# A decoder layer whose down projection reads float32 operands

## What was changed

The down projection reads the hidden block and the down weights as float32, in one matmul where there were three. The splits of the hidden blocks and of the down weights go, with their semaphores. The weights get a buffer of their own and one DMA of 1 MB that waits for no other buffer; the four hidden blocks of a tile get buffers of their own, where two took turns. The probabilities, whose buffer held the down weights, now wait for the splits of the attention weights that lie there.

```diff
-    store = sb("self_w_then_hidden", [P, 4, 2, EC * E], F32R)
+    store = sb("self_w", [P, 4, 2, EC * E], F32R)
+    hidden_rows = sb("hidden", [P, JOBS, HPJ * TOK], F32)
     th = [K3[S][:, b, 0:512] for b in range(2)]
-    hid = [K3[S][:, b, 512:1024] for b in range(2)]
-    h_parts = [[store[:, j, part].rearrange("p (h n) -> p h n", h=HPJ) for part in range(2)] for j in range(JOBS)]
+    hid = [hidden_rows[:, j] for j in range(JOBS)]
...
     s_late = [sem(f"late_w{i}_loaded") for i in range(2)]
-    s_fw = {n: sem(f"f_{n}_loaded") for n in ("wg", "wu", "wd0", "wd1")}
+    s_fw = {n: sem(f"f_{n}_loaded") for n in ("wg", "wu")}
+    s_wd = sem("f_wd_loaded")
     attn_names = ("wq", "wk", "wv", "wo")
...
     fw = Weights(nc, ctx, "f", {"wg": cut(Q3[0], 2048, EC, HID), "wu": cut(Q3[1], 2048, EC, HID),
-                                **{f"wd{i}": cut(late[i], 0, HID // P // 2, E) for i in range(2)}}, s_fw)
+                                }, s_fw)
+    f_wd = sb("f_wd", [P, HID // P, E], F32)
     W = {S: sw, C: cw}
...
             sp.dma_start(fw.raw[n], chunks(a[f"f_{n}"])).then_inc(s_fw[n], 16)
-        def load_ffn_down(i):
-            if i:
-                cw.wait(sp, "wq", "wo")
-            else:
-                sw.wait(sp, "wo")
-                cw.wait(sp, "wk", "wv")
-            waits_alone(sp)
-            n = HID // P // 2
-            sp.dma_start(fw.raw[f"wd{i}"], chunks(a["f_wd"])[:, i * n:(i + 1) * n]).then_inc(s_fw[f"wd{i}"], 16)
...
         load_rows(C, 1, 1)
-        for i in range(2):
-            load_ffn_down(i)
+        sp.dma_start(f_wd[:], chunks(a["f_wd"])).then_inc(s_wd, 16)
         for t in range(NT):
...
                                     ALU.pow).then_inc(L.rstd, 1)
-        def hidden_low(t, j):
-            n = JOBS * t + j
-            pool.wait_ge(f_hhi, n + 1)
-            nc.gpsimd.tensor_tensor(h_parts[j][1], hid[n % 2].rearrange("p (h n) -> p h n", h=HPJ),
-                                    h_parts[j][0].bitcast(F32), ALU.subtract).then_inc(f_hlo, 1)
...
         by_cos(3)
-        fw.split_low(pool, nc.gpsimd, "wd0")
-        fw.split_low(pool, nc.gpsimd, "wd1")
         out_bias(C, 0)
         inverse_deviation(C, 1, 0)
-        for j in range(JOBS):
-            hidden_low(0, j)
-            if j == 1:
-                inverse_deviation(C, 1, 1)
-        hidden_low(1, 0)
+        inverse_deviation(C, 1, 1)
         inverse_deviation(F, 0, 0)
-        hidden_low(1, 1)
         inverse_deviation(F, 0, 1)
-        for j in range(2, JOBS - 1):
-            hidden_low(1, j)
         inverse_deviation(F, 1, 0)
...
             if L is C and t == 0 and x == L.NX // 2:
-                fw.wait(act, f"wd{pr}")
+                if pr:
+                    cw.wait(act, "wq", "wo")
+                else:
+                    sw.wait(act, "wo")
+                    cw.wait(act, "wk", "wv")
             nc.scalar.activation(PT[pr][:, bass.ts(x, 512)], psX[k % 2][:], ACT.Exp).then_inc(L.exp, 1)
...
             nc.scalar.activation(th[n % 2], gate_bank(n)[0][:], ACT.Tanh, scale=0.5).then_inc(f_tanh, 1)
-        def hidden_high(t, j):
-            n = JOBS * t + j
-            act.wait_ge(f_hid, n + 1)
-            if t:
-                act.wait_ge(f_down, NP * (n - JOBS + 1))
-            elif j == 0:
-                act.wait_ge(S.proj, NP * NT)
-            nc.scalar.activation(h_parts[j][0], hid[n % 2].rearrange("p (h n) -> p h n", h=HPJ),
-                                 ACT.Copy).then_inc(f_hhi, 1)
...
         rot_high(3)
-        fw.split_high(act, "wd0")
-        fw.split_high(act, "wd1")
         spread_q(C, 1)
...
                 attn_high(C, 1, 1)
-            hidden_high(0, j)
         input_high(f_xtr, f_xhi, 1)
             gate_tanh(1, j)
-            hidden_high(1, j)
...
             n = JOBS * t + j
             dve.wait_ge(f_tanh, n + 1)
-            if n > 1:
-                dve.wait_ge(f_hlo, n - 1)
-            nc.vector.scalar_tensor_tensor(hid[n % 2], th[n % 2], 1.0, gate_bank(n)[0][:],
+            if n >= JOBS:
+                dve.wait_ge(f_down, NP * (n - JOBS + 1))
+            nc.vector.scalar_tensor_tensor(hid[j], th[n % 2], 1.0, gate_bank(n)[0][:],
                                            ALU.add, ALU.mult).then_inc(f_act, 1)
             dve.wait_ge(f_up, n + 1)
             dve.wait_ge(f_act, n + 1)
-            nc.vector.scalar_tensor_tensor(hid[n % 2], hid[n % 2], 0.5, gate_bank(n)[1][:],
+            nc.vector.scalar_tensor_tensor(hid[j], hid[j], 0.5, gate_bank(n)[1][:],
                                            ALU.mult, ALU.mult).then_inc(f_hid, 1)
-        def last_hidden_low():
-            dve.wait_ge(f_hhi, NT * JOBS)
-            nc.vector.tensor_tensor(h_parts[JOBS - 1][1], hid[(NT * JOBS - 1) % 2].rearrange("p (h n) -> p h n", h=HPJ),
-                                    h_parts[JOBS - 1][0].bitcast(F32), ALU.subtract).then_inc(f_hlo_last, 1)
         def angles():
...
         def down(t, j):
-            if t == NT - 1 and j == JOBS - 1:
-                pe.wait_ge(f_hlo_last, 1)
-            else:
-                pe.wait_ge(f_hlo, JOBS * t + j + 1)
+            pe.wait_ge(f_hid, JOBS * t + j + 1)
             if t == NT - 1 and j == 0:
                 pe.wait_ge(C.on, NP * NT)
                 own_bank = t == NT - 1
                 for h in range(HPJ):
-                    half, k = divmod(HPJ * j + h, HID // P // 2)
-                    wd = fw[f"wd{half}"]
-                    x = bass.ts(r, P)
-                    last = mm3(last_product(F, t, r), h_parts[j][0][:, h, x], h_parts[j][1][:, h, x],
-                               wd[0][:, k], wd[1][:, k], j == h == 0 and (own_bank or r == 0),
-                               j == JOBS - 1 and h == HPJ - 1, shared=True)
+                    last = nc.tensor.matmul(last_product(F, t, r), hid[j][:, h * TOK + r * P:h * TOK + (r + 1) * P],
+                                            f_wd[:, HPJ * j + h], start=j == h == 0 and (own_bank or r == 0),
+                                            stop=j == JOBS - 1 and h == HPJ - 1, skip_group_check=True)
                 last.then_inc(f_down, 1)
...
         fw.wait(pe, *fw.raw)
+        pe.wait_ge(s_wd, 16)
         for j in range(JOBS):
```

More of the change, by code:

```diff
@@ L275, in build @@
     f_gate, f_up, f_down = sem("f_gate"), sem("f_up"), sem("f_down")
-    f_tanh, f_act, f_hid, f_hhi, f_hlo = (sem(f"f_{n}") for n in ("tanh", "gated", "hidden", "hidden_high", "hidden_low"))
-    f_hlo_last = sem("f_last_hidden_low")
+    f_tanh, f_act, f_hid = (sem(f"f_{n}") for n in ("tanh", "gated", "hidden"))
     s_store = sem("out_stored")
@@ L1035, in _ @@
         hidden(1, 3)
-        last_hidden_low()
         add_residual(F, 1, 0)
```

## The program it belongs to

```python
def _L0_ffn_ref(x, w_gate, w_up, w_down):
    gate = jnp.einsum('bsd,hd->bsh', x, w_gate)
    up = jnp.einsum('bsd,hd->bsh', x, w_up)
    gated = jax.nn.silu(gate) * up
    return jnp.einsum('bsh,dh->bsd', gated, w_down)
x = _layernorm(x + self_attention(x))
x = _layernorm(x + cross_attention(x, ctx))
x = _layernorm(x + _L0_ffn_ref(x, w_gate, w_up, w_down))
```

## Baseline

| what | value |
|---|---|
| median of 3 runs | 172.54 us (170.46 to 172.89) |
| span of the profiled execution, slowest core | 169.2 us (cores 166.3 to 169.2) |
| TensorE matmul busy | 109.9 us, 65% |
| TensorE weight load busy | 96.5 us, 57% |
| VectorE busy | 94.0 us, 56% |
| ScalarE busy | 56.5 us, 33% |
| GpSimd busy | 53.9 us, 32% |
| chain that ended last | PE 41%, DMA 24%, DVE 14%, issue 11% |

### Profiler output for the unedited kernel

The page is one execution under the profiler, slowest core; times in us unless marked ns, Lnnn a source line. Parts: engine busy times, 40 slices in busy tenths (PEclk is TensorE's granted clock), DMA queues, the critical chain, the costliest instruction groups (busy, mean ns, idle before and its releaser), DMA issues.

```text
span 169.2 us, 3634 instructions; the slowest of 8 cores (166.3 to 169.2 us)
## 1 busy us (share of the span) xinstructions
PE 109.9 (65%) x1207; PEld 96.5 (57%) x1212; DVE 94.0 (56%) x195; ACT 56.5 (33%) x93; POOL 53.9 (32%) x63
## 2 busy tenths in 40 slices
PE   0177994001997795326063069968889999999950
PEld 0166993000665684216062057757769999999950
DVE  0316789444557778956598074345455554366352
ACT  0534061011523846420750062234441514032400
POOL 5614900059500294640309500001010444125302
PEclk9999999655589999955555555599999999999997
DMA  3893462848114868211201300000000000001101
GB/s 98 214 246 133 129 156 77 223 116 276 36 35 134 272 255 265 78 31 42 82 6 60 97 0 4 0 8 0 4 4 4 0 0 4 0 0 33 33 2 62
DMA packets 8834, 13.61 MB, mean 80 GB/s; under 512 B 1300, under 2 KB 7060, under 8 KB 8804
## 3 DMA queue, kind: packets, MB, share of 16 engines
q1 hardware_dynamic: 8592, 12.82, 25.0%
q0 software_dynamic: 224, 0.56, 1.3%
HBM read 10.67 MB, written 2.65 MB: 79 GB/s over the span
## 4 chain that ended last, share of the span: by engine, by line
PE 41%; DMA 24%; DVE 14%; issue 11%; SPq 4%; ACT 2%; POOL 1%; DVEq 1%; POOLq 0%; ACTq 0%
DMA probs<-in_s_wv 6%; DMA q<-maxima_t 5%; PE pv L1150 5%; DMA x_split_parts<-q 4%; DMA s_split_parts<-k 4%; DMA q_rows<-x_split_parts 4%; PE max_scores L1104 4%; PE chain L1050 3%; PE scores L1050 3%; PE scores L1051 3%; PE scores L1052 3%; PE max_scores L1050 3%; PE chain L1051 3%; PE max_scores L1052 3%; PE chain L1052 3%
## 5 line engine op out<-in xcount | busy, mean ns | idle before, releaser
L499 POOL TENSOR_TENSOR rstd<-rstd,minus_half 128x1 f32<-128x1 f32 x12 | 6.7, 558 | 59.8 <-DVE rstd L846 59.8
L613 ACT ACTIVATE probs<-scores 128x512 f32<-128x512 f32 x24 | 14.1, 595 | 16.6 <-PE scores L1132 16.2
L1150 PE MATMUL pv<-values,probs 128*64 128x64 f32 x384 | 18.1, 244 | 1.0 <-ACT probs L613 1.0
L1150 PEld LDWEIGHTS pv<-values,probs 128*64 128x64 f32 x384 | 15.8, 156 | 3.1 <-issue 2.7
L791 DVE TENSOR_REDUCE maxima<-max_scores 128x8 f32<-128x512 f32 x18 | 11.8, 686 | 8.9 <-PE max_scores L1104 8.9
L505 POOL TENSOR_TENSOR self_w_then_hidden<-s_k,self_w_then_hidden 128x512 fp32r<-128x512 f32 x7 | 9.0, 1291 | 13.4 <-ACT self_w_then_hidden L652 13.4
L482 POOL TENSOR_TENSOR rot<-rot,cos_sin 128x512 f32<-128x512 f32 x4 | 5.6, 1392 | 20.9 <-DMA cos_sin<-cos_sin_table 14.2
L1132 PE MATMUL scores<-q,x_k 97*64 97x256 f16 x64 | 7.7, 331 | 4.7 <-DMA q<-maxima_t 4.7
L1104 PE MATMUL max_scores<-x_k,q 96*128 96x64 f16 x96 | 6.3, 240 | 6.7 <-DVE q L783 6.7
L783 DVE TENSOR_SCALAR q<-q_rows,small_inputs 96x2048 f16<-96x2048 f16 x10 | 7.2, 766 | 5.8 <-DMA q_rows<-x_split_parts 5.1
L1104 PEld LDWEIGHTS max_scores<-x_k,q 96*128 96x128 f16 x96 | 5.3, 127 | 8.7 <-issue 8.6
(11 more groups left out here) (185 smaller groups left out, 380.3 us busy)
## 6 DMA issues: line engine op xcount, KB each, us to landing
probs<-in_late_w SPq DMA_DIRECT2D x2, 512.0 KB, 9.6
q<-in_f_wg SPq DMA_DIRECT2D x1, 1024.0 KB, 5.8
q<-in_f_wu SPq DMA_DIRECT2D x1, 1024.0 KB, 7.8
probs<-in_f_wd SPq DMA_DIRECT2D x2, 512.0 KB, 4.9
q<-in_x_T SPq DMA_DIRECT2D x2, 256.0 KB, 6.5
s_split_parts<-q SPq DMA_DIRECT2D x4, 128.0 KB
s_split_parts<-k SPq DMA_DIRECT2D x4, 128.0 KB
q_rows<-s_split_parts SPq DMA_DIRECT2D x2, 256.0 KB, 3.8
```

The costliest lines, as they stand in the source:

```text
L499: nc.gpsimd.tensor_tensor(rstd[:, t, pr:pr + 1], rstd[:, t, pr:pr + 1], minus_half[:], ALU.pow).then_inc(L.rstd, 1)
L613: nc.scalar.activation(PT[pr][:, bass.ts(x, 512)], psX[k % 2][:], ACT.Exp).then_inc(L.exp, 1)
L1150: last = nc.tensor.matmul(psO[pr][(h % 2) * SEQ:(h % 2 + 1) * SEQ, col:col + VW], PT[pr][:, bass.ts(h, SEQ)], vb(L, t)[:, pr, h * L.VS:h * ...
```

## Measured

Change in run time: +1.9%.

| what | before | after |
|---|---|---|
| median, first comparison | 171.99 us (170.46 to 172.89, 4 runs) | 175.07 us (174.43 to 176.04, 4 runs) |
| ratio | | 1.0193, 95% interval 1.0138 to 1.0248 |
| median, second comparison | 171.11 us (169.32 to 173.26, 17 runs) | 174.85 us (174.22 to 175.70, 6 runs) |
| ratio | | 1.0243, 95% interval 1.0181 to 1.0304 |
| span of the profiled execution | 169.2 us | 173.7 us (cores 169.4 to 173.7) |

The kernel became slower by some 2%, though GpSimd and ScalarE lost 19 us of work between them. Ratios, and the times given with the experiments and behind them, rest on undisturbed runs alone, those in which neither half of the chip ran longer at a lower clock; the medians of this table are over all runs.

A forecast was written before the change was run, and what follows sets the result against it. The prediction took TensorE to bound the end of the feed-forward part; dearer float32 down products add 3 us and the removed splits lie off the path, so 172.5 + 3 = 175.5 us, range 172.0 to 178.0.

The forecast's parts named there:

- The total: Whole kernel: 172.5 + 3 = 175.5 us, range 172.0 to 178.0, chance 0.55 of staying within 2%.
- What bounds the stretch: End of the feed-forward part, 133 to 160 us: TensorE sets it, busy for 26.9 of 27 us.
- The price of a float32 matmul: Down products: one 256-column float32 matmul takes 0.45 to 0.47 us against 0.36, 3 us more over 32.
- its rival: Down products: halves do not overlap, float32 is two passes, 0.24 us; ends at 168.7 us; 0.10 for over 2% faster.
- What the shorter chain gives back: Feed-forward part: without splits ahead of the down products, no more than the breaks in TensorE's work, 0.1 us.
- What is taken away lies off the path: Copies and subtractions splitting hidden blocks (ScalarE, GpSimd) and down weights: claimed off the path; last split caused no wait at 161.65.

## Looking back

### Why the prediction was right, and which of its steps were not

**The total.** The forecast was 175.5 us with a range of 172.0 to 178.0; 175.07 us was measured, 3.1 us above the 171.99 us of before. But the forecast put all of its 3 us on the float32 matmuls. The main cause has two parts of like size. The feed-forward part, from the first gate matmul to the last down record, grew from 36.0 to 37.8 us on every core, because TensorE sets its pace and a float32 matmul holds it longer than the three fp32r matmuls it replaces. And 1.4 us came up in the cross-attention, where GpSimd work that was freed to start earlier collided with VectorE: the stretch from the last rotary copy to the first maxima matmul grew from 5.2 to 6.6 us. The two make 1.8 + 1.4 = 3.2 us. The total was right because one term was too large by about as much as the other was overlooked, so its nearness is luck.

**What bounds the stretch: right.** The forecast said that TensorE, busy for 26.9 of 27 us, sets the end. With half of the float32 down products left out, the feed-forward part shrank by 6.6 us, nearly the full 16 x 0.43 us of the matmuls, and TensorE was still busy for 30.97 of 31 us.

**The price of a float32 matmul: right in kind, a little high.** It was estimated at 0.45 to 0.47 us, from 64-column value products of which two overlap in the halves of the array. Measured in a row without waits, a matmul of 256 columns takes 0.43 us, 3.6 times the fp32r step of 0.12. This decided the sign: read as two passes, the same records would have given 0.24 us and a faster kernel, which the forecast named as its rival. The Trainium skill, page "FP8 and Floating Point Precision", section "TensorE Precision Notes", states four passes through the array for true FP32. The trace agrees: at a granted clock of 1.00, the 2.4 GHz level, four times 256 columns are 0.427 us by an estimate of one column a clock cycle, and 0.431 was measured. Four fp32r steps of 0.12 us would have been 0.48 us, so the float32 matmul is cheaper than that. The excess is 32 x (0.431 - 0.359) = 2.3 us, not 3.

**What the shorter chain gives back: too low.** The forecast allowed 0.1 us, from the busy time of a stretch. The starts show more. Timeline of the kernel before, at the last down products of the first tile:

```profile
143.01 1.30 POOL L505 TENSOR_TENSOR self_w_then_hidden<-s_k,self_w_then_hidden 128x512 fp32r<-128x512 f32 x1 [2.33 <-ACT self_w_then_hidden L652]
...
144.06 0.28 PE L1052 MATMUL chain<-f_wd_hi,self_w_then_hidden 128*128 128x256 f32 x1
144.45 0.35 PE L1050 MATMUL chain<-f_wd_hi,self_w_then_hidden 128*128 128x256 f32 x1
144.65 0.28 PE L1051 MATMUL chain<-f_wd_lo,self_w_then_hidden 128*128 128x256 f32 x1
```

The matmul at 144.45 waited for GpSimd's split, which ended at 144.31. The two steps, 0.39 and 0.20 in place of 0.12, are 0.35 us lost. At 161.65, where the forecast saw no wait, the step is 0.18 and another 0.06 is lost. The records' modelled ends overlap the wait, so a busy share of nearly 100% hid most of it. In the changed kernel the hidden block is ready in time: 2.3 - 0.4 = 1.9 us is what the feed-forward part grew by to the end of its last record (1.8 us to that record's start).

**What is taken away lies off the path: wrong, and the costliest step.** The forecast held that the copies and subtractions that made the high and low parts (the splits) cost nothing on the path. That is nearly true of the splits themselves. But the two splits of the down weights, 4.64 us on GpSimd, had kept the two bias additions behind them until 93 us. Without them the additions run at 82.6 us, beside the first spreading of q on VectorE (three multiplications that lay q out for the score products), which takes 3.65 us in place of 2.08. With the additions moved early in the kernel before and nothing else changed, the stretch from the last rotary copy to the first maxima matmul took 6.6 us on all cores, and the kernel 173.72 us against 169.99 (ratio 1.0243, 1.0152 to 1.0335); with them held back in the changed kernel it took 5.0 to 5.1 us, and on one chip the kernel ran in 171.09 us against 174.76.

**How the two engines collide.** The pieces follow each other like turns at a lock. The first addition starts at 82.64, the first spreading at 83.13; the second addition's record runs from 83.86 for 1.71 us, and the second spreading's from 84.37 for 1.75 us, where one takes 0.74 alone and an addition 1.26. Each waits for the piece of the other engine that began before it. The Trainium skill, page "SBUF — State Buffer", section "Who interferes with whom", says that VectorE and GpSimd share one pair of ports, that the instruction that comes first holds it to its end while the other is fully blocked, and that a tensor_scalar in a 2-port mode takes that pair. The trace agrees: 1.57 us more for three spreadings beside two additions, and none for ScalarE. That the spreading runs in a 2-port mode is not shown by a row of its own.

Not every pair of instructions collides so. VectorE's maxima took 1.28 us for two in the kernel before, in the midst of GpSimd's splits of the down weights (88.45 to 93.09), and as long in the changed kernel with GpSimd idle:

```profile
89.50 1.28 DVE L791 TENSOR_REDUCE maxima<-max_scores 128x8 f32<-128x512 f32 x2
...
91.16 1.28 DVE L756 TENSOR_REDUCE maxima<-max_scores 128x8 f32<-128x512 f32 x2
```

**What stays open.** How much of the measured time each part makes is known from the stretches and not from the times. With the additions held back in the changed kernel, where the longer feed-forward part alone should give about 1.011, the ratios to the kernel before were 1.0177 and 1.0035 on two chips, and the interval of the second ends at 1.0086. With the additions early in the kernel before the ratio was 1.0243, where its stretch accounts for about 1.008 (1.4 of 171 us). The mean spans of the eight cores over the same runs point the same way: the early additions cost 2.6 us in the kernel before and 2.8 us in the changed one, and where the part beyond 1.4 us arises is not shown.

### What to carry to other kernels

Work taken off an engine that is not the bottleneck lets everything behind it on that engine start earlier: list what moves up, and check which instructions of other engines it will then run beside; here it was VectorE's multiplications of q beside GpSimd's additions. One float32 matmul of 256 columns is dearer than three fp32r ones (0.43 against 0.36 us at a granted clock of 1.00), so where TensorE sets the pace, dropping the splits pays only if the waits for them cost more than that. Read waits of a pipelined engine from start to start, since a busy share of 99% can hide 0.4 us.

### What the runs showed that was not expected

- Two additions on a lightly used engine, moved by ten microseconds, cost 1.4 us (1.3 to 1.8 on the cores) on the way to the first maxima matmul, nearly as much as the change's own matmuls (1.8 us).
- The stretch from the first score of the cross-attention to the first gate matmul takes between 28.8 and 31.0 us on the cores of one execution of the kernel before, and scatters alike in the others. Busy times by stretch of the kernel before, core 0 and then core 6 (the granted clock is the third number from the end):

```profile
95.30:124.10 28.80, 23.48 (x414) 19.24 (x414) 14.88 (x33) 12.94 (x21) 1.10 (x2) 0.84 0.01 3
```

```profile
94.20:125.20 31.00, 26.61 (x414) 21.99 (x414) 14.83 (x33) 12.89 (x21) 1.10 (x2) 0.71 0.01 3
```

The same 414 matmuls run at a mean granted clock of 0.84 on one core and 0.71 on the other, which is longer at the lower level, 1.2 GHz, of the two. The time is that of the slowest of eight cores, so this alone moves it by as much as the effects studied here; that is why stretches on all cores told the causes apart where the times did not.
